# Another placing of the pairs, the splits and the first weight parts in a three-layer interaction kernel

## The chip, the cores and the metric

The kernel runs on one core of a Trainium2 chip. The metric is the device time of one execution in microseconds (us); lower is better. The time before is 1256.74 us, the median of 3 runs (1256.61 to 1256.84).

## What is computed

```python
xk = x                                   # x: [1024, 39, 16] = [B, F, D]
for idx, s in enumerate([128, 128, 128]):
    w = weights[idx].reshape(39, fk, s)
    out = jnp.einsum('bid,bjd,ijs->bsd', x, xk, w) + biases[idx][None, :, None]
    outs.append(out); xk = out
return jnp.sum(jnp.concatenate(outs[1:], axis=1), axis=-1)
```

Each layer sums over all pairs of an input field and a field of the layer before. The result is the sum over D of the outputs of the second and third layer. In the code the layers are called 0, 1 and 2. "Layer one's input", which is also layer zero's output, is the tensor that the splits write.

## The kernel before, in words

The 16384 columns (B times D) are cut into 32 chunks of 512, and each chunk into 4 blocks of 128. Every chunk is walked in 40 slots on each of PE, ACT and DVE, ten slots a block. Slot number s stands for block s // 10 and group q = s % 10. The walk of each engine is written out by hand with dictionaries from a slot to extra work (lines 51 to 67); an engine reaches a slot when its own queue does, so the slot numbers of two engines are no common clock.

**Layer 1, the bulk.** A group is 4 of the 39 fields (3 in the last group, q = 9). PE multiplies 128 rows of layer one's input by the group's weights in three matmuls (L483 high times high, L484 high times low, L485 low times high), because both sides are split into a rounded high part and a low part: `o0h`, `o0l` for the input, `w1h`, `w1l` for the weights. The result lands in one of five PSUM buffers `p` (RING = 5), so PE at slot s waits until the user of slot s - 5 has read it. Groups q = 1, 3, 6, 8 are scaled field by field on ACT (L310, `scale_group`) and added on POOL (L260 to L277); the other six groups are taken by DVE, four (three) fused multiply-adds a group (L399, `mac_group`). POOL adds both halves to `o1t`, which PE multiplies with the diagonal matrix `xd` after slot 7 of the next block (L500, `g_sum`), and ACT copies the result (`copy_g`).

**Layer 0.** For each chunk DVE makes seven products z(t) of `xs` and `xa` (`make_pairs`, L374, three buffers), and PE multiplies each with `w0s` into one PSUM buffer, `o0_p` (`layer0`, L460, each product two matmul instructions, as the numbers are float32). This is done one chunk ahead: in chunk c the products for chunk c + 1 are made by DVE in slots `DVE_PAIRS` (0, 4, 8, ... 24) and used by PE just ahead of the group of slots `PE_PAIRS` (9, 13, ... 33). When the seventh is in, ACT writes the high part of layer one's next input (`split_o0`, L299) after its work of slot ACT_O0 = 36, and DVE the low part (`split_low`, L381, reads the high part) ahead of its work of slot DVE_O0 = 37. PE waits for both ahead of the first group of a chunk (lines 469 to 471).

**The start.** The first chunk is cut in three pieces, which the code calls stages 0, 1, 2 (128, 128 and 256 columns); stage 3 is the second chunk. Stage 0 is made ahead of all; stages 1 to 3 have tables of their own for chunk 0 (`DVE_FIRST`, ahead of DVE's group; `PE_FIRST`, behind PE's group), and the splits for stages 1 and 2 stand in slots 10 and 19 (`SPLIT_FIRST`). The weights `w1` come in ten parts of four fields on SP's queue. ACT rounds part k to `w1h` (`high_weights`, L293) and DVE (even k) or POOL (odd k) subtracts to get `w1l` (`low_weights`, L170). `ACT_WEIGHTS` and `DVE_WEIGHTS` say in which slot of chunk 0 the later parts are taken, and in block 0 PE waits for the parts of each group. SP's queue loads, in this order: the pairs of stage 0, parts 0 to 6, the pairs of stage 1, parts 7 to 9, the pairs of stage 2, the first diagonal, and then what the later chunks need.

**Layer 2** is 39 matmuls of w2 with the copied results, four times in the run; the last is done at the end.

Of the kernel before, what the change touches and what calls it, by code (L numbers as in the profile page):

```python
# [12 lines left out]
NT = -(-SHIFTS // REP)  # L13
# [13 lines left out]
NQ = -(-F // 4)  # L27
# [20 lines left out]

ND = len(dve_fields(0))

PE_PAIRS = {9 + 4 * t: t for t in range(NT)}
DVE_PAIRS = {4 * t: t for t in range(NT)}
PE_G = 7
PE_LAYER2 = {9 + n: range(5 * n, min(5 * n + 5, F)) for n in range(8)}
DVE_FIRST = {4: ((1, 0),), 5: ((1, 1), (1, 2)), 6: ((1, 3),), 7: ((1, 4), (1, 5)), 8: ((1, 6),)}
PE_FIRST = {6: ((1, 0), (1, 1), (1, 2)), 7: ((1, 3),), 8: ((1, 4), (1, 5)), 9: ((1, 6),)}
DVE_FIRST.update({11 + t: ((2, t),) for t in range(NT)})
PE_FIRST.update({12 + t: ((2, t),) for t in range(NT)})
DVE_FIRST.update({28 + t: ((3, t),) for t in range(NT)})
PE_FIRST.update({29 + t: ((3, t),) for t in range(NT)})  # L60
SPLIT_FIRST = {10: 1, 19: 2}
ACT_O0 = 3 * NQ + 6
DVE_O0 = 3 * NQ + 7
ACT_Y2 = 17
ACT_WEIGHTS = {0: (3, 4, 5), 1: (6, 7), 3: (8, 9)}
DVE_WEIGHTS = {2: 6, 4: 8}
ACT_G = 8


# [3 lines left out]
def rows_of(t):  # L73
    return min(REP, SHIFTS - REP * t) * F
# [8 lines left out]
def w1_part(q):  # L83

    return slice(W1P * q, min(W1P * q + W1P, F))
# [17 lines left out]
def cin_kernel(nc: bass.Bass, xp, xq, xt, w0, b0, w1, b1, w2, b2, out, tail):  # L103
# [4 lines left out]
    with ctx:  # L108
# [57 lines left out]
        def low_weights(eng, q):  # L166

            eng.wait_ge(w1h_ready, q + 1)
            at = w1_part(q)
            eng.tensor_tensor(w1l[:, at, :], w1raw[:, at, :], w1h[:, at, :].bitcast(f32), ALU.subtract)\  # L170
               .then_inc(w1l_ready[q], 1)

        def set_ones(eng, k):

            eng.wait_ge(ones_set, 2)
            with nc.allow_non_contiguous_dma(reason="single ones, once"):
                for b in range(GB):
                    eng.dma_start(xd[D * b:D * b + D, k, :, b, F:FX], ones[0:D, :]).then_inc(ones_in[k], 16)
# [3 lines left out]
        @block.sync  # L182
        def _(sp):
            def load_pairs(st):

                c, a, e = STAGES[st]
                cols = slice(c * CH + a, c * CH + e)
                if c >= 2:
                    sp.wait_ge(z_ready, (st - 1) * NT)
                if c == 0:  # L190
                    p = rows_of(NT - 1)
                    sp.dma_start(xa[:, 0, a:e], xq[:, cols]).then_inc(first_in[st], 16)  # L192
                    sp.dma_start(xs[:, 0:NT - 1, a:e], xp[:, 0:NT - 1, cols]).then_inc(first_in[st], 16)  # L193
                    sp.dma_start(xs[0:p, NT - 1, a:e], xp[0:p, NT - 1, cols]).then_inc(first_in[st], 16)  # L194
                    return
                sp.dma_start(xa[:, c % 2, :], xq[:, cols]).then_inc(xa_in[c % 2], 16)
                for t in range(NT):
                    p = rows_of(t)
                    sp.wait_ge(z_ready, (st - 1) * NT + t + 1)
                    sp.dma_start(xs[0:p, t, :], xp[0:p, t, cols]).then_inc(xs_in[t], 16)  # L200

            def load_diagonal(c):
                if c == 0:
                    sp.wait_ge(ones_set, 2)
                if c >= 2:
                    sp.wait_ge(g_summed, (c - 1) * BPC)
                for b in range(GB):
                    sp.dma_start(xd[D * b:D * b + D, c % 2, :, b, 0:F],
                                 xt[D * b:D * b + D, c * BPC:(c + 1) * BPC, :]).then_inc(xd_in[c % 2], 16)

            def store_y1(k):
                at, n = (ENDS[k] - BATCHES[k]) * GB, BATCHES[k] * GB
                sp.wait_ge(g_ready, ENDS[k])
                sp.dma_start(out[0:S, at:at + n], gs[:, F, 0:n]).then_inc(y1_stored, 16)

            def store_y2(k):
                at, n = (ENDS[k] - BATCHES[k]) * GB, BATCHES[k] * GB
                sp.wait_ge(y2_ready, k + 1)
                sp.dma_start(out[S:2 * S, at:at + n], y2[:, 0:n]).then_inc(y2_stored, 16)

            load_pairs(0)
            for q in range(NW):
                if q == 7:
                    load_pairs(1)
                at = w1_part(q)
                sp.dma_start(w1raw[:, at, :], w1[:, at, :]).then_inc(w1_in[q], 16)  # L226
            load_pairs(2)
            load_diagonal(0)
            sp.dma_start(b2row[:, :], b2.rearrange("(a s) -> a s", a=1).broadcast_to([TAIL, S])).then_inc(b2_in, 16)
            load_pairs(LEAD + 1)  # L230
            sp.dma_start(xn[:, BPC:NB, :], xt[:, BPC:NB, :]).then_inc(xn_in[1], 16)
            set_ones(sp, 1)
            load_diagonal(1)
            sp.dma_start(w2s[:, :, :], w2[:, :, :]).then_inc(w2_in, 16)
            for c in range(2, NCH):
                load_pairs(LEAD + c)
                load_diagonal(c)
                for k, end in enumerate(ENDS):
                    if c - 1 == end // BPC:
                        store_y1(k)  # L240
                    if c - 2 == end // BPC:
                        store_y2(k)
            store_y2(len(ENDS) - 2)
            store_y1(len(ENDS) - 1)
            sp.wait_ge(tail_ready, 1)
            sp.dma_start(tail[:, :], y2t[:, :]).then_inc(y2_stored, 16)
            sp.wait_ge(y1_stored, len(ENDS) * 16)
            sp.wait_ge(y2_stored, len(ENDS) * 16)
# [31 lines left out]
        def _(act):  # L280
# [9 lines left out]
            def high_weights(q):  # L290

                act.wait_ge(w1_in[q], 16)
                act.activation(w1h[:, w1_part(q), :], w1raw[:, w1_part(q), :], ACT.Copy).then_inc(w1h_ready, 1)  # L293

            def split_o0(st):

                c, a, e = STAGES[st]
                act.wait_ge(z_used, (st + 1) * NT)
                act.activation(o0h[:, c % 2, a:e], o0_p[:, a:e], ACT.Identity, bias=bias[:, 0:1]).then_inc(o0h_ready, 1)  # L299

            def scale_group(b, q):

                g, k = b * NQ + q, ACT_GROUPS.index(q)
                if b:
                    act.wait_ge(pool_done, (b - 1) * POOL_OPS + max(k, 1))
                elif k == 0:
                    act.wait_ge(w0_ready, 3)
                act.wait_ge(p_ready, g + 1)
                for j, i in enumerate(fields_of(q)):
                    mul = act.activation(tm[:, k, S * j:S * j + S], p_p[g % RING][:, S * j:S * j + S], ACT.Copy,  # L310
                                         scale=xn[:, b, i:i + 1])
                mul.then_inc(t_ready, 1)
# [24 lines left out]
            for c in range(NCH):  # L337
                if c == 1:
                    act.wait_ge(xn_in[1], 16)
                for slot in range(SLOTS):  # L340
# [3 lines left out]
                    if c == 0 and slot in SPLIT_FIRST:  # L344
                        split_o0(SPLIT_FIRST[slot])
                    if c == 0 and slot in ACT_WEIGHTS:
                        for k in ACT_WEIGHTS[slot]:
                            high_weights(k)
# [5 lines left out]
                    if q in act_groups(b):  # L354
                        scale_group(b, q)
                    if slot == ACT_O0 and c + 1 < NCH:
                        split_o0(LEAD + c + 1)
# [3 lines left out]
        def _(dve):  # L361
# [60 lines left out]
            for c in range(NCH):  # L422
                if c == 1:
                    dve.wait_ge(xn_in[1], 16)
                for slot in range(SLOTS):
                    if c == 0:
                        if slot in DVE_WEIGHTS:
                            low_weights(dve, DVE_WEIGHTS[slot])
                        for st, t in DVE_FIRST.get(slot, ()):
                            make_pairs(st, t)  # L430
                        if slot in SPLIT_FIRST:
                            split_low(SPLIT_FIRST[slot])
                    elif slot in DVE_PAIRS and c + 1 < NCH:
                        make_pairs(LEAD + c + 1, DVE_PAIRS[slot])
                    if slot == DVE_O0 and c + 1 < NCH:
                        split_low(LEAD + c + 1)
# [15 lines left out]
        def _(pe):  # L452
# [67 lines left out]
            for c in range(NCH):  # L520
                for slot in range(SLOTS):
                    b, q = c * BPC + slot // NQ, slot % NQ
                    if c * BPC in ENDS and slot in PE_LAYER2:
                        layer2(ENDS.index(c * BPC), PE_LAYER2[slot])
                    if c and slot in PE_PAIRS and c + 1 < NCH:
                        layer0(LEAD + c + 1, PE_PAIRS[slot])
                    group(b, q)
                    if c == 0:
                        for st, t in PE_FIRST.get(slot, ()):
                            layer0(st, t)  # L530
# [45 lines left out]
```

## Time and profile before

| what | value |
|---|---|
| median of 3 runs | 1256.74 us |
| the profiled execution's own time | 1256.97 us |
| its span, first to last instruction | 1255.2 us |
| mean granted TensorE clock | 0.997 of full |
| PE busy | 1223.4 us, 97% |
| DVE busy | 971.1 us, 77% |
| POOL busy | 818.2 us, 65% |
| ACT busy | 661.8 us, 53% |
| the chain that ended last | 96% PE |

The profiled execution took 1.8 us more than its span and 0.23 us more than the median. PE's busy time counts overlapping matmuls once; successive matmuls of 512 columns start 0.23 us apart though each is shown 0.39 us long. A chunk without layer 2 takes 36.0 us.

### The profile page before, as it was taken

The numbers are of one execution on the slowest core, as the hardware profiler recorded it, in microseconds if no ns is written. First come the engines' busy times: TensorE is split into PE (matmuls) and PEld (weight loads), VectorE is DVE, ScalarE is ACT, GpSimd is POOL, SyncE is SP. The second block draws the span as 40 slices with busy tenths as digits, with TensorE's granted clock in tenths as the row PEclk, the third lists the DMA queues.
The fourth block names the chain that finished last, engine by engine and source line by source line (L and its number), as shares of the span: only waits on it lengthen the run. The fifth ranks groups of instructions, "written<-read, shape, count | busy, mean of one in ns | idle before, by whom it ended". The sixth has DMA issues, their size and how long they took to land.

```text
span 1255.2 us, 18816 instructions
## 1 busy us (share of the span) xinstructions
PE 1223.4 (97%) x4884; PEld 907.0 (72%) x4884; DVE 971.1 (77%) x3232; ACT 661.8 (53%) x2220; POOL 818.2 (65%) x776
## 2 busy tenths in 40 slices
PE   5999999999999999999999999999999999999998
PEld 4677777777777777777777777777777777777776
DVE  5888888888886488888888887388888888888285
ACT  3455555555554355555555555255555555555153
POOL 4467677667776376766677776267666767776174
PEclk8999999999999999999999999999999999999999
DMA  7731111122221021112222111111122221111000
GB/s 183 244 92 59 53 45 32 60 62 62 62 57 45 27 63 55 41 36 61 62 62 62 57 50 31 49 57 40 39 61 62 62 62 57 48 28 54 14 1 3
DMA packets 63151, 72.24 MB, mean 58 GB/s; under 512 B 25911, under 2 KB 34746, under 8 KB 62787
## 3 DMA queue, kind: packets, MB, share of 16 engines
q1 hardware_dynamic: 61567, 70.04, 19.2%
q10 hardware_dynamic: 1476, 0.99, 0.3%
q8 instruction: 39, 0.64, 0.2%
q14 instruction: 69, 0.57, 0.1%
HBM read 69.95 MB, written 1.05 MB: 57 GB/s over the span
## 4 chain that ended last, share of the span: by engine, by line
PE 96%; issue 1%; SPq 1%; DVE 1%; DMA 0%; ACT 0%; DVEq 0%; ACTq 0%
PE p L483 24%; PE p L484 23%; PE p L485 23%; PE o_p L460 15%; PE g_p L500 5%; PE y_p L513 5%; PE y_p L537 1%; SPq L226 1%; DMA gs<-w 0%; DVE acc L399 0%; DVE z L374 0%; ACT tm L310 0%; SPq L194 0%; SPq L192 0%; SPq L193 0%
## 5 line engine op out<-in xcount | busy, mean ns | idle before, releaser
L399 DVE SCALAR_TENSOR_TENSOR acc<-p,xn,acc 128x128 f32<-128x128 f32 x2692 | 746.9, 343 | 213.7 <-PE p L485 211.1
L310 ACT ACTIVATE tm<-p,xn 128x128 f32<-128x128 f32 x2044 | 585.7, 370 | 536.5 <-PE p L485 490.1
L483 PE MATMUL p<-w1h,o0h 128*128 128x512 f32 (+1 forms) x1280 | 626.9, 490 | 14.2 <-issue 8.7
L264 POOL TENSOR_TENSOR su<-su,tm 128x512 f32<-128x512 f32 x255 | 352.6, 1383 | 249.0 <-ACT tm L310 248.9
L485 PE MATMUL p<-w1h,o0l 128*128 128x512 f32 (+1 forms) x1280 | 499.5, 390 | 0.0
L484 PE MATMUL p<-w1l,o0h 128*128 128x512 f32 (+1 forms) x1280 | 499.4, 390 | 0.0
L483 PEld LDWEIGHTS p<-w1h,o0h 128*128 128x128 f32 x1280 | 241.1, 188 | 127.9 <-issue 49.0
L484 PEld LDWEIGHTS p<-w1l,o0h 128*128 128x128 f32 x1280 | 242.2, 189 | 98.9 <-issue 52.2
L485 PEld LDWEIGHTS p<-w1h,o0l 128*128 128x128 f32 x1280 | 241.1, 188 | 52.4
L260 POOL TENSOR_TENSOR su<-tm 128x512 f32<-128x512 f32 x128 | 181.4, 1417 | 126.3 <-ACT tm L310 126.0
L460 PE MATMUL o_p<-z,w0s 117*128 117x512 f32 (+4 forms) x476 | 233.8, 576 | 12.0 <-DVE z L374 11.9
L374 DVE TENSOR_TENSOR z<-xs,xa 117x512 f32<-117x512 f32 (+4 forms) x238 | 167.8, 709 | 1.2 <-DMA xs<-xp 0.5
L460 PEld LDWEIGHTS o_p<-z,w0s 117*128 117x128 f32 (+1 forms) x476 | 91.2, 197 | 34.2 <-DVE w0s L405 9.3
L267 POOL TENSOR_TENSOR hs<-su 128x256 f32<-128x256 f32 x128 | 105.3, 823 | 10.0
L273 POOL TENSOR_TENSOR hs<-hs,acc 128x256 f32<-128x256 f32 x127 | 101.9, 803 | 14.9 <-DVE acc L399 5.2
L500 PE MATMUL g_p<-xd,o1t 128*128 128x320 f32 x256 | 89.8, 432 | 2.3 <-DVE o1t L445 2.3
L277 POOL TENSOR_TENSOR o1t<-hs 128x128 f32<-128x128 f32 x127 | 68.8, 542 | 10.0
L320 ACT ACTIVATE gs<-g_p 128x320 f32<-128x320 f32 x128 | 57.0, 445 | 31.7 <-PE g_p L500 29.4
L513 PE MATMUL y_p<-gs,w2s 128*128 128x320 f32 x234 | 67.2, 434 | 0.0
L500 PEld LDWEIGHTS g_p<-xd,o1t 128*128 128x128 f32 x256 | 48.2, 188 | 13.7 <-DVE o1t L445 2.6
L513 PEld LDWEIGHTS y_p<-gs,w2s 128*128 128x128 f32 x234 | 44.1, 190 | 17.1 <-ACT gs L320 0.8
L381 DVE SCALAR_TENSOR_TENSOR o0l<-o_p,bias,o0h 128x512 fp32r<-128x512 f32 (+2 forms) x34 | 24.5, 720 | 37.0 <-ACT o0h L299 37.0
(21 smaller groups left out, 153.7 us busy)
## 6 DMA issues: line engine op xcount, KB each, us to landing
xs<-xp SPq DMA_DIRECT2D x186, 234.0 KB
xa<-xq SPq DMA_DIRECT2D x31, 234.0 KB
xs<-xp SPq DMA_DIRECT2D x31, 156.0 KB
xd<-xt SPq DMA_DIRECT2D x256, 9.8 KB, 1.7
w2s<-w SPq DMA_DIRECT2D x1, 2496.0 KB, 9.1
xn<-xt SPq DMA_DIRECT2D x1, 2418.0 KB, 11.5
gs<-w SPq DMA_DIRECT2D x9, 256.0 KB, 6.5
xs<-xp SPq DMA_DIRECT2D x2, 351.0 KB
```

The lines of the kernel that those rows point to most:

```text
L260: pool.tensor_tensor(su[:, :], tm[:, 0, :], tm[:, 1, :], ALU.add).then_inc(pool_done, 1)
L264: pool.tensor_tensor(su[:, :], su[:, :], tm[:, k, :], ALU.add).then_inc(pool_done, 1)
L267: pool.tensor_tensor(hs[:, :, :].rearrange("p a s -> p (a s)"), su[:, 0:2 * S], su[:, 2 * S:4 * S], ALU.add).then_inc(pool_done, 1)
L310: mul = act.activation(tm[:, k, S * j:S * j + S], p_p[g % RING][:, S * j:S * j + S], ACT.Copy, scale=xn[:, b, i:i + 1])
L374: dve.tensor_tensor(z[0:p, u % ZR, 0:e - a], xs[0:p, t, a:e], xa[0:p, c % 2, a:e], ALU.mult)\
L399: dve.scalar_tensor_tensor(out=dst, in0=src, scalar=xn[:, b, i:i + 1], in1=dst if n else b1row[:, :], op0=ALU.mult, op1=ALU.add)\
L460: pe.matmul(o0_p[:, a:e], w0s[0:p, t, :], z[0:p, u % ZR, 0:e - a], start=(t == 0), stop=(t == NT - 1))\
L483: pe.matmul(dst, high, wh, start=True, stop=False)
L484: pe.matmul(dst, high, wl, start=False, stop=False)
L485: pe.matmul(dst, low, wh, start=False, stop=True).then_inc(p_ready, 1)
L500: pe.matmul(g_p[:, 0:GB * FX], o1t[:, b % 2, :], xd[:, c % 2, k, :, :].rearrange("p b f -> p (b f)"), start=True, stop=True).then_inc(g_su ...
L513: mm = pe.matmul(y2_p[:, 0:n], w2s[:, i, :], gs[:, i, 0:n], start=(i == 0), stop=(i == F - 1))
```

## The change

It moves work between slots and moves one load; no instruction is added or removed.

- Products for the next chunk: DVE slots 0, 4, 7, 11, 14, 18, 21 (were 0, 4, 8, ... 24), PE slots 9, 13, 16, 20, 23, 27, 30 (were 9, 13, ... 33).
- Splits: ACT after slot 33 (was 36), DVE ahead of slot 35 (was 37).
- Start: stage 1's products stand in DVE slots 7 and 9 (were 4 to 8), in PE behind slots 8 and 9 (were 6 to 9). Stage 3's stand in DVE slots 25 to 31 (were 28 to 34), in PE behind slots 27 to 33 (were 29 to 35).
- Weights: ACT takes part 7 in slot 3 (was 1) and parts 8 and 9 in slot 4 (was 3). DVE takes part 8 in slot 5 (was 4).
- SP loads stage 1's pairs behind part 9 (was ahead of part 7).

```diff
-PE_PAIRS = {9 + 4 * t: t for t in range(NT)}
-DVE_PAIRS = {4 * t: t for t in range(NT)}
+DVE_PAIRS = {(7 * t + 1) // 2: t for t in range(NT)}
+PE_PAIRS = {slot + 9: t for slot, t in DVE_PAIRS.items()}
 PE_G = 7
 PE_LAYER2 = {9 + n: range(5 * n, min(5 * n + 5, F)) for n in range(8)}
-DVE_FIRST = {4: ((1, 0),), 5: ((1, 1), (1, 2)), 6: ((1, 3),), 7: ((1, 4), (1, 5)), 8: ((1, 6),)}
-PE_FIRST = {6: ((1, 0), (1, 1), (1, 2)), 7: ((1, 3),), 8: ((1, 4), (1, 5)), 9: ((1, 6),)}
+DVE_FIRST = {7: ((1, 0), (1, 1), (1, 2)), 9: ((1, 3), (1, 4), (1, 5), (1, 6))}
+PE_FIRST = {8: ((1, 0), (1, 1), (1, 2)), 9: ((1, 3), (1, 4), (1, 5), (1, 6))}
 DVE_FIRST.update({11 + t: ((2, t),) for t in range(NT)})
 PE_FIRST.update({12 + t: ((2, t),) for t in range(NT)})
-DVE_FIRST.update({28 + t: ((3, t),) for t in range(NT)})
-PE_FIRST.update({29 + t: ((3, t),) for t in range(NT)})
+DVE_FIRST.update({25 + t: ((3, t),) for t in range(NT)})
+PE_FIRST.update({27 + t: ((3, t),) for t in range(NT)})
 SPLIT_FIRST = {10: 1, 19: 2}
-ACT_O0 = 3 * NQ + 6
-DVE_O0 = 3 * NQ + 7
+ACT_O0 = 3 * NQ + 3
+DVE_O0 = 3 * NQ + 5
 ACT_Y2 = 17
-ACT_WEIGHTS = {0: (3, 4, 5), 1: (6, 7), 3: (8, 9)}
-DVE_WEIGHTS = {2: 6, 4: 8}
+ACT_WEIGHTS = {0: (3, 4, 5), 1: (6,), 3: (7,), 4: (8, 9)}
+DVE_WEIGHTS = {2: 6, 5: 8}
...
             load_pairs(0)
             for q in range(NW):
-                if q == 7:
-                    load_pairs(1)
                 at = w1_part(q)
                 sp.dma_start(w1raw[:, at, :], w1[:, at, :]).then_inc(w1_in[q], 16)
+            load_pairs(1)
             load_pairs(2)
```

## Rows read from the trace of the kernel before

**Rows 1.** The page: span, and busy time (share of the span) and instructions by engine.

```profile
span 1255.2 us, 18816 instructions
PE 1223.4 (97%) x4884; PEld 907.0 (72%) x4884; DVE 971.1 (77%) x3232; ACT 661.8 (53%) x2220; POOL 818.2 (65%) x776
```

**Rows 2.** PE's waits: us in total, times, longest.

```profile
PE o_p L460 <- DVE z L374: 11.9, 5, 9.0
PE p L483 <- issue: 8.7, 31, 0.5
```

**Rows 3.** Timeline of a chunk's end: start, us, instruction, count, [idle before, releaser].

```profile
241.01 0.40 PE L485 MATMUL p<-w1h,o0l 128*128 128x512 f32 x1
...
242.16 2.16 DVE L399 SCALAR_TENSOR_TENSOR acc<-p,xn,acc 128x128 f32<-128x128 f32 x8 [1.14 <-PE p L485]
...
243.12 0.40 PE L485 MATMUL p<-w1h,o0l 128*128 128x512 f32 x1
...
243.62 1.15 ACT L310 ACTIVATE tm<-p,xn 128x128 f32<-128x128 f32 x4 [0.96 <-PE p L485]
...
244.63 0.71 ACT L299 ACTIVATE o0h<-o_p,bias 128x512 fp32r<-128x512 f32 x1
...
245.38 0.75 DVE L381 SCALAR_TENSOR_TENSOR o0l<-o_p,bias,o0h 128x512 fp32r<-128x512 f32 x1 [1.06 <-ACT o0h L299]
...
245.64 0.34 PE L485 MATMUL p<-w1h,o0l 128*128 128x384 f32 x1
...
246.19 0.19 PEld L483 LDWEIGHTS p<-w1h,o0h 128*128 128x128 f32 x1 [0.54 <-issue]
...
246.76 0.40 PE L485 MATMUL p<-w1h,o0l 128*128 128x512 f32 x1
```

**Rows 4.** PE's timeline, last matmuls of slots 19 and 20 of a chunk.

```profile
227.46 0.34 PE L485 MATMUL p<-w1h,o0l 128*128 128x384 f32 x1
...
228.10 0.39 PE L485 MATMUL p<-w1h,o0l 128*128 128x512 f32 x1
```

**Rows 5.** Timelines of POOL and DVE: additions, and products that meet them.

```profile
178.16 1.29 POOL L260 TENSOR_TENSOR su<-tm 128x512 f32<-128x512 f32 x1
178.22 1.78 DVE L374 TENSOR_TENSOR z<-xs,xa 117x512 f32<-117x512 f32 x1
...
246.78 1.29 POOL L264 TENSOR_TENSOR su<-su,tm 128x512 f32<-128x512 f32 x1 [0.65 <-ACT tm L310]
...
264.57 1.87 POOL L264 TENSOR_TENSOR su<-su,tm 128x512 f32<-128x512 f32 x1 [1.21 <-ACT tm L310]
264.60 0.69 DVE L374 TENSOR_TENSOR z<-xs,xa 117x512 f32<-117x512 f32 x1
```

**Rows 6.** DVE's products from 60 to 1250 us: count, ns min/median/max, first and last start, forms.

```profile
L374 DVE TENSOR_TENSOR z<-xs,xa x210: 674/684/1782, 67.4 to 1195.9; 117x512 f32<-117x512 f32 x90, 78x512 f32<-78x512 f32 x15
```

**Rows 7.** Timeline of the start: SP's queue, ACT and PE.

```profile
13.55 2.03 SPq L226 DMA_DIRECT2D gs<-w  x3
...
18.58 0.63 ACT L293 ACTIVATE w1h<-gs 128x512 fp32r<-128x512 f32 x1 [2.40 <-DMA gs<-w]
...
20.39 0.47 PE L483 MATMUL p<-w1h,o0h 128*128 128x512 f32 x1 [1.50 <-ACT tm L310]
...
22.54 0.59 PE L460 MATMUL o_p<-z,w0s 117*128 117x128 f32 x2 [1.21 <-DVE z L374]
23.82 1.22 PE L460 MATMUL o_p<-z,w0s 117*128 117x128 f32 x4 [0.69 <-DVE z L374]
...
31.06 0.47 PE L483 MATMUL p<-w1h,o0h 128*128 128x512 f32 x1 [1.04 <-ACT o0h L299]
```

**Rows 8.** Windows of the start, PE alone: us, PE busy, granted clock, DMA share, GB/s.

```profile
18.90:22.50 3.60, 0.94 (x3) 1.00 0.92 277
22.50:29.50 7.00, 6.27 (x21) 0.52 0.20 52
```

**Rows 9.** PE's timeline: its wait for stage 3's first product.

```profile
51.90 1.12 PE L460 MATMUL o_p<-z,w0s 117*128 117x512 f32 x2 [0.74 <-DVE z L374]
```

## The prediction

> **What bounds the kernel now.** The page comes first: PE is busy for 97% of the span, no other engine above 77% [rows 1]. A change that leaves PE's instructions as they are can only win PE's idle time, so the next view is PE's waits. Two entries are large [rows 2]: waits for a product z, 11.9 us in 5 times, of which 9.0 us are the very first and stay; and 8.7 us in 31 times put down to "issue". Thirty-one is the number of chunk ends, so the third view is the timeline of one such end [rows 3]. Slot 39's last matmul starts at 245.64. ACT writes the high part of the next input at 244.63, DVE waits 1.06 us for it and writes the low part from 245.38 to 246.13, and PE's next weight load starts at 246.19. So "issue" is the low part: it is the last thing ready, though no releaser is named. Where nothing is waited for, last matmuls either side of such a step are 228.10 - 227.46 = 0.64 us apart [rows 4]; here it is 246.76 - 245.64 = 1.12 [rows 3]. A chunk end costs 0.48 us, twice what its wait shows (0.24; the rest is the refilling of PE). With 31 x 0.24 = 7.4 for the refilling, all of them cost 8.7 + 7.4 = 16.1 us.
>
> **The steady state, part by part.** PE's products move forward, the seventh from slot 33 to slot 30, so the high part can be written after slot 33. I walk the same chunk end with the rows' own numbers [rows 3]. ACT's scaling starts 243.62 - 243.12 = 0.50 after its slot's last matmul, so for slot 33 (last matmul at 241.01) at 241.51, and the split follows 244.63 - 243.62 = 1.01 later: 242.52 to 243.23. DVE starts slot 34's group at 242.16; its four operations issue 0.26 apart (eight in 2.16), so it is free at 243.2. It writes the low part from 243.26 to 244.01, where it was 246.13. PE could start its next chunk at 245.82, so this is 1.8 us early. What is late next? DVE's group of slot 35, behind the split, frees the buffer of slot 40: start 243.93, done about 245.05, 0.8 us early. Slots 37 and 39 follow at 244.97 and 246.02 (slot 39's matmul ends at 245.98), and three operations later, at 246.80, DVE is free. The next chunk's first product starts there, 0.6 us, and slot 40's group is done at 248.5; PE's slot 45 starts five slots of 0.70 us (243.12 - 241.01 over three) after 245.82, at 249.3. Again 0.8 us early. I take the whole chunk-end cost as gone: 30 ends after the first, 16.1 - 0.5 = **15.6 us**. Bounds: 0, if the wait has another cause, and 15.6.
>
> The other moves here I cost at nothing. The products are as many as before; DVE has 23% of the span idle, and each is used nine slots after it is made, over 6 us. DVE's fifth and seventh product wait for a z buffer that PE frees only one slot earlier, but DVE reaches that slot after PE has finished the group. The copies for the next chunk are issued as each product is made, so they come no later against their use. If DVE's cover of 0.8 us is gone, each 0.1 us beyond costs 3 us a run.
>
> **The port.** A product reads two SBUF inputs, and so does POOL's addition. In the walk the product starts at 246.80 and POOL's addition at 246.78 [rows 5]. Such meetings are in the trace: POOL 0.03 us ahead, the product takes 0.69 us and the addition is stretched from 1.29 to 1.87; POOL 0.06 us ahead, the product takes 1.78 [rows 5]. The meeting after slot 19 (POOL by 0.03) has the geometry of the new one and comes once a chunk, and the median of 210 products is 0.684 us [rows 6], so I take 0 for it; the other bound is 1.1 us a chunk, less the 0.8 us of cover.
>
> The Trainium skill (SBUF — State Buffer, "Who interferes with whom") says that a DVE instruction with two SBUF inputs and a GpSimd instruction that reads SBUF contend, and that whoever issues first blocks the other for the whole instruction. Read strictly, POOL's head start of 0.02 us would make the new product the loser in each chunk, which is the second rival below; by it the sum would come to 1244.5. The rows at 264.57 and 264.60 don't agree with that strict reading, those at 178.16 and 178.22 do [rows 5].
>
> **The start.** ACT sat 2.40 us waiting for part 7 of w1, because stage 1's pairs were loaded ahead of it, with parts 7 to 9 issued only from 13.55 on; slot 1's scaling stood behind, and PE waited 1.50 us at slot 6 for it [rows 7]. With one part only in ACT's slot 1, that scaling can start as soon as slot 1 is done, about 16.2: the 1.50 us go. The three issues of stage 1's pairs move past the three of the parts; the bytes are the same, so the pairs land when part 9 did, an estimated 2 us behind part 7's 18.58 [rows 7], just ahead of DVE's slot 7 at about 21. The rest of PE's way to slot 10 had waits of 1.21 and 0.69 us for products and 1.04 us for the split [rows 7], and ran at half clock: 0.52 granted from 22.50 to 29.50 with PE busy 6.27 us, after 3.60 us in which PE was busy only 0.94 [rows 8]. At 2.4 GHz in place of 1.2 that work is done in 6.27 x 0.52 = 3.3 us, 3.0 less. After the change slots 6 and 7 follow slot 5 without idle, and slot 8 waits some 0.3 us for DVE's low part 8, so the stretch that was idle is mostly busy; I take it that the clock stays up. The seven products now come in two bursts right behind DVE groups, and the waits for them stay, some 1.3 us in place of 1.9. Slot 10's wait for the split stays. Sum: 1.5 + 3.0 + 0.6 = **5.1 us**, slot 10 at 26.0 in place of 31.06. Bounds: 1.5 (the clock falls again, the waits stay) and 6.4 (no wait for a product either).
>
> Stage 3: its first product was waited for 0.74 us (0.9 with the refilling) [rows 9], made one slot ahead of its use. Now it has two slots of lead, but that is 0.7 us more, less than a meeting with POOL can cost; I take 0.1 of the 0.9, and 0.5 for the first chunk end: **0.6 us**, bounds 0 and 1.4. SP's later loads move forward with the products that release them. Layer 2 and the tail are untouched.
>
> **The sum** is 15.6 + 5.1 + 0.6 = 21.3 us against the profiled execution's 1256.97, whose span is 1255.2: 1235.7. The median of the runs lies 0.23 lower, so 1235.5. A measurement of this kernel tells about 0.2%, 2.5 us, from no change.
>
> **Rivals.**
> 1. The clock falls again in the start, or products are late there. For: PE still has gaps between 21 and 26 us. Against: it is busy twice as long in the stretch that preceded the fall. 3.0 to 3.6 us of the gain are lost: 1238.5 to 1239. Chance 0.12.
> 2. The port goes to POOL at every chunk start. For: 0.04 us would decide it, and the walk is no more exact. Against: the 0.03 us meeting that DVE wins. The product takes 1.78 in place of 0.68 [rows 5], 1.1 less 0.8 of cover is 0.3 us, x30 = 9: 1244.5. Chance 0.10.
> 3. The change doesn't do what it says: the "issue" wait is a price of PE's own at a chunk start, not the low part. For: no releaser is named. Against: the weight load starts 0.06 us behind the split's end [rows 3]. The start alone is left: 1256.7 - 5.2 = 1251.5. Chance 0.05.
> 4. Slower: the products at slots 0, 4 and 7 all lose the port. 3 x 1.1 = 3.3 us of delay meets a cover at slot 7's group of about 1.6 us (done at 253.8, needed by slot 12 at 255.5), so PE waits 1.7 us a chunk, 50 us in 30 chunks: 1285. It decides from a delay of 2.3 us on, where the wait of 0.7 us a chunk eats the 21 us. For: DVE's load lies closer together now. Against: the median of 0.684 [rows 6]. Chance 0.02.
>
> The forecast has 0.68; 0.03 is for others. The range from 1232 to 1244.5 holds the forecast with its bounds (1.3 us more at the start, 0.8 at stage 3, and 1.5 for the walk), rival 1 and the near edge of rival 2. Faster by over 0.2%: 0.96; within 0.2%: 0.01; slower: 0.03.
>
> **What would show it.** Right: no "issue" wait of PE at chunk ends; a period of 35.5 us where it was 36.0; the low part written some 1.8 us before slot 40; slot 10 near 26 us with the clock at 1.00 from 19 to 30; products at slot 0 of 0.68 us. Wrong: a new wait of PE for DVE's multiply-adds near slot 5 (rival 2) or slot 12 (rival 4), the clock at 0.5 near 25 us (rival 1), or the 31 waits still there (rival 3).

## The result and the profile after

The changed kernel took 1246.08 us, the median of 5 runs (1244.56 to 1246.51), against 1256.74: a ratio of 0.9911, with a 95% interval of 0.9897 to 0.9925. That is 0.9% faster, clear of the noise, but above the forecast range (1232 to 1244.5), and half of the forecast gain. The profiled execution took 1244.76 us.

The page's first lines, and PE's waits (us in total, times, longest us):

```profile
span 1243.0 us, 18816 instructions
PE 1220.4 (98%) x4884; PEld 910.1 (73%) x4884; DVE 1010.0 (81%) x3232; ACT 666.9 (54%) x2220; POOL 807.0 (65%) x776
```

```profile
PE o_p L459 <- DVE z L373: 12.4, 6, 9.3
...
PE p L482 <- DVE acc L398: 0.6, 3, 0.2
```

The 31 "issue" waits of [rows 2] are gone. Three waits for DVE's multiply-adds are new, and the waits for products did not get shorter. DVE's busy time rose by 39 us with the same instructions, 36 of them in its products (L373): these now often start behind an addition of POOL, last longer, and are counted busy all the while. The timeline of one chunk's end, to be laid beside [rows 3]:

```profile
239.91 0.71 ACT L298 ACTIVATE o0h<-o_p,bias 128x512 fp32r<-128x512 f32 x1
...
240.65 0.75 DVE L380 SCALAR_TENSOR_TENSOR o0l<-o_p,bias,o0h 128x512 fp32r<-128x512 f32 x1
...
243.03 0.34 PE L484 MATMUL p<-w1h,o0l 128*128 128x384 f32 x1
...
243.67 0.40 PE L484 MATMUL p<-w1h,o0l 128*128 128x512 f32 x1
...
244.19 0.68 DVE L373 TENSOR_TENSOR z<-xs,xa 117x512 f32<-117x512 f32 x1
```

The low part is written 1.6 us before slot 39's last matmul, and the last matmuls of slots 39 and 40 are 0.64 us apart, where they were 1.12. That is the forecast step. But three of the 30 later chunk starts look like this one (PE, POOL and DVE):

```profile
315.21 1.29 POOL L263 TENSOR_TENSOR su<-su,tm 128x512 f32<-128x512 f32 x1 [0.36 <-ACT tm L309]
315.32 1.73 DVE L373 TENSOR_TENSOR z<-xs,xa 117x512 f32<-117x512 f32 x1
...
318.14 0.51 PE L482 MATMUL p<-w1h,o0h 128*128 128x512 f32 x1 [0.21 <-DVE acc L398]
...
318.95 1.29 POOL L259 TENSOR_TENSOR su<-tm 128x512 f32<-128x512 f32 x1
319.04 1.75 DVE L373 TENSOR_TENSOR z<-xs,xa 117x512 f32<-117x512 f32 x1
```

POOL's addition started 0.11 us ahead, DVE's product took 1.73 us, DVE's group of slot 0 came late for PE's slot 5, and then the product at slot 4 lost as well. (A meeting is called lost when DVE's product at slot 0 is the one that waits.) Such a chunk takes 36.25 us where the others take 35.53: 0.72 us each. The last matmuls of its slots 4 and 5:

```profile
317.53 0.39 PE L484 MATMUL p<-w1h,o0l 128*128 128x512 f32 x1
...
318.71 0.40 PE L484 MATMUL p<-w1h,o0l 128*128 128x512 f32 x1
```

They are 1.18 us apart where other chunks have 0.70, so the wait shown as 0.21 us costs 0.48. The other 0.23 us come at slot 12 (0.93 for 0.70), behind the product at slot 4.

Where did the rest go? Three last matmuls of a slot divide the run, here those of slot 20 and 40 of the first chunk and slot 0 of the last chunk:

```profile
44.55 0.39 PE L484 MATMUL p<-w1h,o0l 128*128 128x512 f32 x1
...
65.99 0.40 PE L484 MATMUL p<-w1h,o0l 128*128 128x512 f32 x1
...
1197.20 0.40 PE L484 MATMUL p<-w1h,o0l 128*128 128x512 f32 x1
```

Before, these stood at 44.08, 66.33 and 1210.83. So the start up to slot 20 became 0.47 us longer (forecast: 5.1 shorter), slots 20 to 40 became 22.25 - 21.44 = 0.8 shorter (forecast 0.6), the 30 chunks 1144.50 - 1131.21 = 13.3 shorter (forecast 15.6, less 3 x 0.72 = 2.2 for the lost meetings), and what follows 1.4 longer (forecast 0). Together -0.5 + 0.8 + 13.3 - 1.4 = 12.2 us, which is 1256.97 - 1244.76.

The start, POOL's additions, DVE's products and PE's wait ahead of slot 10:

```profile
22.50 1.27 POOL L259 TENSOR_TENSOR su<-tm 128x512 f32<-128x512 f32 x1
...
22.62 2.76 DVE L373 TENSOR_TENSOR z<-xs,xa 117x128 f32<-117x128 f32 x3
...
23.91 2.75 POOL L263 TENSOR_TENSOR su<-su,tm 128x512 f32<-128x512 f32 x2
...
26.34 1.60 DVE L373 TENSOR_TENSOR z<-xs,xa 117x128 f32<-117x128 f32 x4
...
26.74 0.86 POOL L266 TENSOR_TENSOR hs<-su 128x256 f32<-128x256 f32 x1
...
29.66 0.77 PE L482 MATMUL p<-w1h,o0h 128*128 128x512 f32 x1 [0.89 <-ACT o0h L298]
```

Windows of the start and of the end, PE alone (us, PE busy, granted clock, DMA share, GB/s):

```profile
17.85:28.09 10.24, 7.58 (x36) 1.00 0.57 153
28.09:34.92 6.83, 5.94 (x16) 0.50 0.10 29
...
1229.60:1233.00 3.40, 2.93 (x14) 0.50 0.05 10
```

Slot 10 starts at 29.66, not at 26.0, and the clock then stands at half until 34.92, so slots 10 to 12 take 1.28 us a slot where they took 0.70. Slots 0 and 1 and the first matmul of slot 2 ran at half clock too: the matmuls start 0.43 us apart (15.29 to 15.72), and 0.23 from 17.85 on, where the record of the clock begins (a window ahead of that entry shows 1.00, which the spacing contradicts). From slot 0 to slot 5 that is 4.47 us where it was 3.52; before, these slots ran at the full clock. The end has one more wait to be read with its window, that of the last `g_sum`:

```profile
1228.74 0.81 PE L499 MATMUL g_p<-xd,o1t 128*128 128x320 f32 x2 [2.32 <-DVE o1t L444]
```

The wait of 2.32 us was there before, too. Now the clock fell 0.8 us behind the wait's end; in the kernel before it stayed up, as this window of its profile shows:

```profile
1243.70:1252.50 8.80, 8.73 (x78) 1.00 0.02 6
```

### The profile page after: what moved, and what is told of

It is laid out like the page before. It is cut to its first block, busy times and chain, and to the rows that moved or that the text cites. A ratio compares the mean times of both kernels' runs of the same rounds, so it can differ in the third digit from the quotient of the medians.

```text
span 1243.0 us, 18816 instructions
## 1 busy us (share of the span) xinstructions
PE 1220.4 (98%) x4884; PEld 910.1 (73%) x4884; DVE 1010.0 (81%) x3232; ACT 666.9 (54%) x2220; POOL 807.0 (65%) x776
## 4 chain that ended last, share of the span: by engine, by line
PE 96%; DVE 2%; DMA 1%; issue 1%; ACT 0%; SPq 0%; DVEq 0%; ACTq 0%
PE p L482 23%; PE p L483 23%; PE p L484 23%; PE o_p L459 15%; PE g_p L499 6%; PE y_p L512 5%; DVE acc L398 1%; PE y_p L536 1%; DVE z L373 1%; DMA gs<-w 1%; ACT tm L309 0%; SPq L224 0%; DVE w1l L170 0%; DVE acc L394 0%; ACT o0h L298 0%
## 5 line engine op out<-in xcount | busy, mean ns | idle before, releaser
L259 POOL TENSOR_TENSOR su<-tm 128x512 f32<-128x512 f32 x128 | 164.5, 1285 | 139.6 <-ACT tm L309 139.6
L459 PE MATMUL o_p<-z,w0s 117*128 117x512 f32 (+4 forms) x476 | 233.2, 574 | 12.4 <-DVE z L373 12.4
L373 DVE TENSOR_TENSOR z<-xs,xa 117x512 f32<-117x512 f32 (+4 forms) x238 | 204.2, 862 | 8.8 <-PE o_p L459 8.0
L272 POOL TENSOR_TENSOR hs<-hs,acc 128x256 f32<-128x256 f32 x127 | 124.1, 977 | 15.9 <-DVE acc L398 6.2
L266 POOL TENSOR_TENSOR hs<-su 128x256 f32<-128x256 f32 x128 | 96.1, 751 | 10.0
L398 DVE SCALAR_TENSOR_TENSOR acc<-p,xn,b1row 128x128 f32<-128x128 f32 x128 | 44.4, 347 | 33.7 <-PE p L484 30.6
L276 POOL TENSOR_TENSOR o1t<-hs 128x128 f32<-128x128 f32 x127 | 60.3, 475 | 10.0
```

The costliest lines, as they stand in the source:

```text
L259: pool.tensor_tensor(su[:, :], tm[:, 0, :], tm[:, 1, :], ALU.add).then_inc(pool_done, 1)
L272: pool.tensor_tensor(hs[:, :, :], hs[:, :, :], acc[:, b % 2, :, :], ALU.add).then_inc(pool_done, 1)
L373: dve.tensor_tensor(z[0:p, u % ZR, 0:e - a], xs[0:p, t, a:e], xa[0:p, c % 2, a:e], ALU.mult)\
L398: dve.scalar_tensor_tensor(out=dst, in0=src, scalar=xn[:, b, i:i + 1], in1=dst if n else b1row[:, :], op0=ALU.mult, op1=ALU.add)\
L459: pe.matmul(o0_p[:, a:e], w0s[0:p, t, :], z[0:p, u % ZR, 0:e - a], start=(t == 0), stop=(t == NT - 1))\
```

## The experiments

They ran in three groups, each beside the kernel before on one chip (three different ones; which chip the result came from is not on record): the first four (kernel before 1257.05 us), the next four from always_late on (1258.08), and splits_back and third_stage_clear (1257.90). Single runs of the kernel before lay between 1254.8 and 1259.9 there. Within a group times are compared, across groups ratios to the kernel before.

**The changed kernel again.** No edit.

> The changed kernel once more, to see what of its profile repeats. Theory 1 (the start's gain is eaten by the clock and by products that lose the port to POOL; at the chunk starts the port is lost now and then): 1244.5 to 1246.5 us, 0 to 5 products at slot 0 of over 1.5 us with 0.73 us of PE's time for each, the clock low in one stretch of about 7 us between 20 and 40 us. Theory 2 (the profile shown was an odd one): slot 10 starts near 26 us and the time is near 1241.

It took 1254.27 us (1251.79 to 1256.45; ratio 0.9975, 0.9964 to 0.9987), outside both expectations: of the 10.7 us of gain 2.8 were left. Its profile, of the slowest of its executions (1256.45 us), has 18 lost meetings at slot 0, not 3, and PE's waits from 60 to 1240 us say so:

```profile
PE p L482 <- DVE acc L398: 3.8, 18, 0.2
```

The 30 chunks took 1141.4 us, where the changed kernel's would take 1131.2 - 2.2 = 1129.0 without its three; 12.4 us for 18 lost meetings, 0.69 each (0.72 in a plain chunk, 0.44 in one with layer 2). Two chunk starts of this one execution, POOL's additions and DVE's products:

```profile
209.41 1.29 POOL L263 TENSOR_TENSOR su<-su,tm 128x512 f32<-128x512 f32 x1 [0.65 <-ACT tm L309]
...
209.44 1.80 DVE L373 TENSOR_TENSOR z<-xs,xa 117x512 f32<-117x512 f32 x1
```

```profile
245.65 1.87 POOL L263 TENSOR_TENSOR su<-su,tm 128x512 f32<-128x512 f32 x1 [0.64 <-ACT tm L309]
...
245.68 0.68 DVE L373 TENSOR_TENSOR z<-xs,xa 117x512 f32<-117x512 f32 x1
```

The same 0.03 us of head start; in one case DVE loses 1.1 us, in the other POOL is stretched by 0.6. The meeting stands on the edge, so the time of this kernel depends on some nanoseconds. That holds for 15 of the 18, with POOL 0.035 to 0.038 us ahead, where 12 others were won at 0.028 to 0.038. The remaining three lie in chunks 8, 9 and 11 (counted from 0) with POOL 0.12, 0.08 and 0.30 us ahead; they are the three that the first profile lost too, and why the distance is larger there was not looked into.

**The later chunks alone, and the start alone.**

```diff
 # steady_only: the kernel before, and from the second chunk on
+DVE_PAIRS = {(7 * t + 1) // 2: t for t in range(NT)}
+PE_PAIRS = {slot + 9: t for slot, t in DVE_PAIRS.items()}
+ACT_O0 = 3 * NQ + 3
+DVE_O0 = 3 * NQ + 5
 # start_only: the changed kernel, and from the second chunk on
+PE_PAIRS = {9 + 4 * t: t for t in range(NT)}
+DVE_PAIRS = {4 * t: t for t in range(NT)}
+ACT_O0 = 3 * NQ + 6
+DVE_O0 = 3 * NQ + 7
```

> The kernel before with the new slots of products and splits from the second chunk on; the first chunk and the loads as before. Theory 1: all of the gain is in the 30 later chunk ends, 15.6 us less 0.73 for each lost port: 1241.2 to 1244.5. Theory 2 (the start carries a part of the 12 us, and a later chunk end gives less than 0.48): 1245 to 1250.

> The changed kernel with the old slots of products and splits from the second chunk on; the first chunk and the loads as changed. Theory 1: the start is worth 0 to 1 us, 1255.5 to 1257, its first slots 4 us earlier than before and all of it lost by slot 14 to half clock and to waits for products. Theory 2 (the start is worth the forecast 5 us in most executions): 1251 to 1252.

In steady_only the first chunk keeps its split slots too, in start_only those of the change. The later chunks alone: 1253.64 us, as the whole change on this chip (1254.27), with 18 lost meetings. Its number lies outside both expectations, above the first for the reason just shown (1257.05 - 15.6 + 18 x 0.69 = 1253.9), and by chance nearer to the second; the profile decides for the first, since its periods are again 35.53 or 36.25 us. The start alone: 1257.58 (ratio 1.0003, 0.9993 to 1.0012), no difference. The gain is all in the later chunks, and the start gave nothing.

**The first product out of the meeting.**

```diff
 PE_PAIRS = {slot + 9: t for slot, t in DVE_PAIRS.items()}
+DVE_PAIRS = {max(slot, 1): t for slot, t in DVE_PAIRS.items()}
```

> The changed kernel, but from the second chunk on the first product of a chunk is made behind slot 0's group, one microsecond later, so that it no longer starts together with POOL's addition. Theory 1 (the 0.73 us chunks are lost meetings at the port): no product near slot 0 over 1.3 us, all periods 35.53 us, 1242 to 1244. Theory 2 (something else delays those chunks, a load for example): some periods are still 36.25 us and the time is 1244.5 to 1246.5.

It took 1241.66 us (1241.15 to 1244.26; ratio 0.9876, 0.9859 to 0.9892), 12.6 under the changed kernel on the same chip. From 60 to 1240 us PE waits only at the very end:

```profile
PE g_p L500 <- DVE o1t L445: 2.3, 1, 2.3
PE y_p L537 <- ACT gs L320: 0.5, 1, 0.5
```

All periods of chunks without layer 2 are 35.51 us. Here the product starts 1.07 us after the addition, waits for its end only, and takes 0.77 (other products of this kernel still take over 1 us each, some two in a chunk, and PE waits for none of them):

```profile
244.71 1.29 POOL L264 TENSOR_TENSOR su<-su,tm 128x512 f32<-128x512 f32 x1 [0.64 <-ACT tm L310]
...
245.78 0.77 DVE L374 TENSOR_TENSOR z<-xs,xa 117x512 f32<-117x512 f32 x1
```

**The meeting lost in every chunk.** One DVE operation on a single column ahead of the product:

```diff
+                        if slot == 0:
+                            dve.tensor_scalar(junk[:, :], bias[:, 2:3], 1.0, None, ALU.mult)
                         make_pairs(LEAD + c + 1, DVE_PAIRS[slot])
```

> The changed kernel with one DVE operation on a single column ahead of each chunk's first product, so that this product starts some 0.1 us behind POOL's addition in every chunk and not 0.03. Theory 1 (which engine gets the port is decided by some 0.04 us): all 30 products at slot 0 take about 1.8 us, every period is 36.25 us and the time is 1241.5 + 30 x 0.73 = 1263 us, over the kernel before. Theory 2 (the long chunks are scattered for another reason): as the changed kernel, 1252 to 1256.

It took 1263.3 us (ratio 1.0038, 1.0023 to 1.0053): the expected number, and 0.4% slower than the kernel before. A chunk start, and PE's waits:

```profile
248.84 1.29 POOL L264 TENSOR_TENSOR su<-su,tm 128x512 f32<-128x512 f32 x1 [0.65 <-ACT tm L310]
248.87 0.14 DVE L435 TENSOR_SCALAR junk<-bias 128x1 f32<-128x1 f32 x1
248.93 1.75 DVE L374 TENSOR_TENSOR z<-xs,xa 117x512 f32<-117x512 f32 x1
```

```profile
PE p L485 <- DVE acc L399: 7.3, 30, 0.2
```

0.06 us later for one instruction, and all 30 meetings are lost. With 0, 18 and 30 lost meetings (first_product_later, again, always_late) the 30 chunks of the profiles took 1128.4, 1141.4 and 1148.2 us: 13.0 / 18 = 0.72 and 19.8 / 30 = 0.66 us a meeting. The periods here are 36.19 us and not the expected 36.25, so a part of the 21.6 us between the medians (1263.3 and 1241.7) lies outside these chunks, and this chip had the kernel before 1 us slower; that the expected number came out so closely is in part luck.

**The splits back in slots 36 and 37,** the products left as in first_product_later.

```diff
-ACT_O0 = 3 * NQ + 3
-DVE_O0 = 3 * NQ + 5
+ACT_O0 = 3 * NQ + 6
+DVE_O0 = 3 * NQ + 7
```

> first_product_later with the two splits back in slots 36 and 37, the products left in their new slots, in the first chunk too. Theory 1 (a chunk end waits for the low part alone, and the splits' slots are what moved it): the wait of 0.24 us and the cost of 0.48 are back at 31 chunk ends, 1241.5 + 31 x 0.48 = 1256.5 us. Theory 2 (the products' slots gave the gain, or the price of a chunk start is PE's own and vanished for another reason): 1241 to 1243.

It took 1257.74 us (ratio 0.9998, where the same kernel with the early splits had 0.9876), and the old wait is back in number and size (the expectation was 1256.5):

```profile
PE p L483 <- issue: 8.4, 31, 0.5
```

So the wait at a chunk's end was that for the splits, of which the low part is the last, and the splits' slots carry the gain. The other half, the splits in their new slots with the products in their old ones, was not run, so whether the products had to move at all is not shown.

**The start: products without POOL's additions.** On top of the first product's new place, POOL's additions of block 0 wait for the second piece's products:

```diff
                 pool.wait_ge(t_ready, 4 * b + 2)
+                if b == 0:
+                    pool.wait_ge(z_ready, 2 * NT)
```

> first_product_later, and POOL's additions of block 0 wait until all products of the first chunk's second piece are made, so these meet no addition. Theory 1 (three products that lost the port cost 1.0, 1.1 and 0.5 us on the way to slot 10): slot 10 some 2.5 us earlier after slot 8, the time 2 us under first_product_later: 1239.5. Theory 2 (that way is bound by the weights and by half clock, the products would be waited for anyway): 1241 to 1242.

It took 1237.67 us, a ratio of 0.9837 (0.9823 to 0.9852) where the kernel that it is built on had 0.9876: 0.4%, some 4 to 5 us, twice what was expected. Set beside the profile of its base, slot 20's last matmul comes 3.3 us earlier (41.97, was 45.26), the 30 chunks take the same, and what follows them is 3.0 us shorter (44.4, was 47.4). The products:

```profile
24.16 0.69 DVE L376 TENSOR_TENSOR z<-xs,xa 117x128 f32<-117x128 f32 x3
...
25.80 0.69 DVE L376 TENSOR_TENSOR z<-xs,xa 117x128 f32<-117x128 f32 x3
```

Three take 0.69 us where they took 2.76. The clock is the other part: behind the slow first slots it did not fall again, neither at slot 10 nor at the end. In the base's profile, its slowest execution (1244.26 us, the others 1241.2 to 1241.9), it was at half from 28.57 for 6.8 us and from 1226.65 for 6.8 us. Why the end kept its clock here, where no edit touches it, is open.

```profile
21.00:31.00 10.00, 8.42 (x40) 1.00 0.38 98
31.00:43.00 12.00, 10.18 (x44) 1.00 0.73 220
```

**The clock.** Matmuls that nobody reads fill PE's idle time in the start and in the wait at the end; with and without POOL held.

```diff
+            for _ in range(5):
+                pe.matmul(g_p[:, :], su[:, 0:128], su[:, :], start=True, stop=True)
             for t in range(NT):
...
+                        fill({8: 4, 9: 2}.get(slot, 0), g_p)
                         for st, t in PE_FIRST.get(slot, ()):
+                            if (st, t) == (1, 2):
+                                fill(3, g_p)
                             layer0(st, t)
+                        fill(3 if slot == 9 else 0, g_p)
...
+            fill(8, o0_p)
             g_sum(NB - 1)
```

> first_product_later with matmuls whose result nobody reads: five ahead of the first layer-0 matmul, some in each of PE's waits up to slot 10, eight in the wait at the end. Theory 1 (half clock costs 1.3 to 2.5 us in slots 0 to 4, up to 2 us after slot 10 and 1.4 to 3 at the end): the clock stays at 1.00 from slot 0 on, 3 to 5 us under first_product_later, 1237 to 1238.5, and executions closer together. Theory 2 (the clock costs little since other waits take its place): 1241 to 1242.

> pool_held and clock_kept together, with fewer added matmuls ahead of slot 10. Theory 1: both gains add up, 1234.5 to 1237 us, slot 10 near the 26 us of the forecast. Theory 2: they cover each other, no better than the better one of the two.

1238.26 us (ratio 0.9841, 0.9826 to 0.9856) and 1236.69 us (0.9827, 0.9811 to 0.9843). The first is some 4 us under its base (0.9876). In the second two of the added groups ahead of slot 10 are smaller or left out. The five early matmuls did not do what they were for: the clock rose at 4.87 and was at half again from 11.70 to 18.52, behind two pauses of PE of 1.55 and 0.52 us, so slots 0 to 2 were slow all the same. With those ahead of slot 10 and at the end there was no half clock from 18.5 us (20.3 in the second) until the last matmul; pool_held without them had none either, so what they did at the end rests on clock_kept beside its base. Both together give less than the sum, and the profiles show why: pool_held already had the full clock at slot 10 and at the end. As to how the 4 us of clock_kept split, its slot 20 comes 2.7 us ahead of the base's (42.59) and its end is 3.0 us shorter, again beside the base's slowest execution; which matmuls do how much was not measured one by one.

**The third stage.** On top of both, the second chunk's first product ahead of DVE's slot 24:

```diff
-DVE_FIRST.update({25 + t: ((3, t),) for t in range(NT)})
+DVE_FIRST.update({25 + t if t else 24: ((3, t),) for t in range(NT)})
```

> held_and_clock with the first product of the second chunk made ahead of DVE's slot 24 and not 25, where POOL is not adding. Theory 1 (its product of 1.38 us, which met an addition, is what PE waits for at slot 28): that wait goes, slot 27 to 28 takes 2.1 us and not 2.77, the time 0.7 us lower, 1236.0. Theory 2 (PE would wait for the second product or a load instead): no change, 1236.7.

It took 1235.71 us (1235.44 to 1235.97; ratio 0.9826, 0.9811 to 0.9841). Its ratio is that of held_and_clock, so the times can't tell; the profile can. The product took 0.68 us, and the last matmuls of slots 27 and 28 are 2.10 us apart and not 2.77, as the first theory has it:

```profile
43.56 0.68 DVE L377 TENSOR_TENSOR z<-xs,xa 117x512 f32<-117x512 f32 x1
```

This is the fastest version of the study, 22 us under the kernel before on its chip. It comes near the time that was forecast for the change, but by chance: it has four more edits.

## Why the prediction was wrong

**The chunk end (15.6 us): right in mechanism and size.** The low part was written early, all 31 ends fell to 0.64 us, and a period without a lost meeting is 35.53 us, 0.5 shorter: 13.3 + 2.2 = 15.5 us without the three lost ones. Rival 3, a price of PE's own, fell with splits_back.

**The port (0 us): a failed step of 2.2 us in this result, and of up to 20 in others.** The prediction let DVE win because the meeting after slot 19 was won at 0.03 us. It was: 27 times in the first profile. But the walk's 0.02 us was really 0.028 to 0.038, the edge lies there, and 15 more of the 30 meetings went the other way in another execution. A walk exact to 0.05 us can't decide a race whose edge is 0.04. Rival 2 had the mechanism; its price was too small (0.3 us a chunk, measured 0.72). It took the wait for the cost: 0.21 us of wait cost 0.48 at slot 5, with the refilling that the prediction did count at the chunk ends, and the delay made the product at slot 4 lose too, 0.23 us at slot 12. With all 30 lost the chunks took 19.8 us more, nearly the whole forecast gain.

In the traces of the study DVE waited each time when POOL was 0.04 us or more ahead by the records; at 0.035 to 0.038 either won, and below that DVE did. The Trainium skill (SBUF — State Buffer, "Who interferes with whom") says that whoever issues first blocks the other. The traces agree with it from 0.04 us on, and not below. Taken strictly it gives DVE 30 lost meetings, which is what always_late had: 1263 us, and not the 1244.5 that the prediction worked out for that case.

**The start (5.1 us): the largest failed step, 0.5 us lost up to slot 20 and so 5.6 us missed.** Of its terms the wait of 1.50 us at slot 6 did go. "I take it that the clock stays up" failed: it fell at 28.09 for 6.83 us, though PE had been busy for 7.58 of the 10.24 us ahead of it. Slot 10 started 1.4 us earlier than before (29.66, was 31.06), but at slot 20 all of that was gone. And some of slots 0 to 4 ran at half clock in every profile of the study but the one shown before; here that cost 1.0 us, a term the prediction did not have. "The waits for them stay, some 1.3 us" was too small, with 1.27, 0.76, 0.41 and 0.22 us: three of the seven products met an addition of POOL (1.29, 1.35 and 0.81 us in place of 0.28), since the two bursts stand where POOL adds (22.50, 23.91 and 26.74). With POOL held slot 20 came 3.3 us earlier, the clock's part included; how much of it the clock is was not separated. Rival 1 was this case, with 3.0 to 3.6 us lost where 5.6 were; it had a chance of 0.12.

**Slots 20 to 40 (0.6 us): 0.8 measured.** Stage 3's first product did meet an addition, as feared (1.38 us for 0.68, PE waits 0.41 us for it); with it out of the way third_stage_clear took 0.67 us less from slot 27 to 28. **The end (0): 1.4 us longer.** The clock fell at 1229.6 for 3.4 us, in a part that the change does not touch; start_only and splits_back lost as much there (45.7 us behind the last chunk's slot 0, where the kernel before had 44.4). That it can fall behind the end's wait was not considered; the profile before had it at full there.

The errors add up: 5.6 at the start, less 0.2 at slots 20 to 40, 2.3 in the 30 chunks (three lost meetings) and 1.4 at the end are 9.1 us, and 1235.7 + 9.1 = 1244.8. The median of the runs was 1.3 us above the profiled execution; which meetings those runs lost can't be read, as they have no trace.

## What to carry to other kernels

When two engines that share a port are timed from the same third engine, their operations meet at nearly the same distance round after round (0.028 to 0.038 us in 27 of 30 chunks here); a move that shifts one of them by 0.06 us lost the race in all rounds at once. So look, after every new placing, for products of double length that PE waits for, and do not leave such an operation level with its rival: one slot later, 1.07 us behind, it cost nothing here. A wait that the profile can't name is read from what ended last ahead of it. A short wait of PE costs its refilling too, at a chunk's end and at slot 5 alike some twice what is shown.

## What the runs showed of the hardware that was not expected

- A DVE operation with two SBUF inputs against POOL's addition: at a recorded head start of POOL of 0.035 to 0.038 us either may win, below that DVE won each time, with 0.04 us or more DVE waited each time (1.73 to 1.80 us for 0.68 where it came right behind). If DVE wins, the addition takes 1.87 us for 1.29.
- The same program lost 3 such meetings in one execution and 18 in another, and its medians in the two series were 1246.08 and 1254.27 us, while the medians of the kernel before stayed within 1.4 us. Whether the chip or the execution decides is not shown.
- The granted clock can fall to half in the last 0.3 us of a 2.3 us wait before the last matmuls, or up to 1.6 us behind it, in seven of the nine profiles with this wait. What follows the chunks took 1.3 to 1.6 us more where it was low for 3.4 us, and 3 us more where it was low for 6.8. In the profile before and in pool_held it did not fall there, with the same wait.
